# Output projection of an attention layer turned over: the weights stationary and the heads moving, both divided into two parts, and each sequence's sum turned once at its end

### What is the reference?

```python
# x: (32, 256, 128), 32 sequences of 256 tokens
xn = layernorm(x)
# attention: 16 heads of 64, softmax over the queries
q, k, v = (einsum('bld,hdk->bhlk', xn, W) + b for W, b in ((Wq, bq), (Wk, bk), (Wv, bv)))
attn = softmax(einsum('bhqd,bhkd->bhqk', q, k) / 8 + causal_mask, axis=2)
out = einsum('bhqk,bhkd->bhqd', attn, v)
heads = out.transpose(0, 2, 1, 3).reshape(32, 256, 1024)
a = heads @ Wc + bc                                   # the output projection
# experts: 8, of which each token takes 2, and one shared by all
shared = swiglu((xn @ sw1.T + sb1) * (xn @ sw3.T + sb3)) @ sw2.T + sb2
routed = sum(cw[e] * (swiglu((xn @ w1[e].T + b1[e]) * (xn @ w3[e].T + b3[e])) @ w2[e].T + b2[e]) for e in top2)
return x + a + routed + shared
```

### What was edited?

Wc is divided once, at the start, into a high part (ScalarE's copy to fp32r) and a rest (VectorE's subtraction). In each step ScalarE's copy of the heads out of PSUM gives their high part, and VectorE subtracts it from the bank for the rest. The projection is then, for each of the two pairs of heads, three fp32r products of 256 columns with the weights stationary, so that the sum in p_acc has the output features on the partitions. The shared expert's second product is turned over in the same way and stays a float32 product. At the end of a sequence VectorE adds the bias (now one number a partition), TensorE turns the sum with two transposes into the upper half of p_o, and ScalarE copies it to the tile that is stored; this lies two steps later than before, as does the store with addition. The turns of the weights w13 and w2 at the start are moved to other steps. Some tiles now lie in the buffer `raw`. New semaphores are left out below.

```diff
@@ -47,13 +47,13 @@
 def order_of_adds(end):
 
     of_tile, of_seq, n = {}, {}, 0
-    for k in range(DS * end + 3):
+    for k in range(DS * end + 5):
         if Duo(k - 3, end).routed:
             for i in range(2):
                 of_tile[Duo(k - 3, end).r, i] = n
                 n += 1
-        if k % DS == 2 and k > DS:
-            of_seq[k // DS - 1] = n
+        if k % DS == 0 and k >= 2 * DS:
+            of_seq[k // DS - 2] = n
             n += 1
     return of_tile, of_seq
@@ -114,14 +114,14 @@
...
-        wc = sb("wc", [P, PAIRS, P])
+        wc = [sb(f"wc{part}", [P, PAIRS, P], F32R) for part in range(2)]
-        out_bias = sb("out_bias", [P, 3, P])
+        out_bias = sb("out_bias", [P, 3])
@@ -160,18 +160,21 @@
         slots = sb("slots", [P, HALVES * RT, 2], I32)
 
         xT = [sb(f"xT{par}", [P, 2, L], F32R) for par in range(2)]
+        yT = raw[:, 1, 1024 - L:1024]
         yout = [sb(f"yout{par}", [P, KT, P]) for par in range(2)]
 
         qk = sb("qk", [P, 2, 2, L])
-        masked_s = sb("masked_s", [P, 2, 2, SW])
+        masked_flat = sb("masked_s", [P, 4 * SW])
+        masked_s = masked_flat[:, :].rearrange("p (x h l) -> p x h l", x=2, h=2)
+        wc_raw = masked_flat[:, 0:PAIRS * P].rearrange("p (c n) -> p c n", n=P)
         probs = sb("probs", [P, 2, 2, 2, SW])
         neg_max = sb("neg_max", [P, 2, 2, KT])
         denom = sb("denom", [P, 2, KT, 4])
         rdenom = sb("rdenom", [P, 2, KT, 4])
         vs = sb("vs", [P, 2, KT, 2 * P])
-        headsT = sb("headsT", [P, 2, 2 * L])
-
-        xu = sb("xu", [P, 2, 2, P])
+        headsT = [sb(f"headsT{part}", [P, 2, 2 * L], F32R) for part in range(2)]
+
+        xu = raw[:, 0, 0:4 * P].rearrange("p (r i d) -> p r i d", r=2, i=2)
         xuT = [sb(f"xuT{part}", [P, 2, P], F32R) for part in range(2)]
         h3 = sb("h3", [P, 2, 2 * P])
         hgl = sb("hgl", [P, 2, 2 * P])
@@ -179,9 +182,9 @@
         lclip = sb("lclip", [P, 2, P])
         th = sb("th", [P, 2, P])
         tg = sb("tg", [P, 2, P])
-        act_a = sb("act_a", [P, 2, 2, P])
+        act_a = raw[:, 2, 4 * P:8 * P].rearrange("p (r i d) -> p r i d", r=2, i=2)
         aT = sb("aT", [P, 2, 2, P])
-        yu = sb("yu", [P, 2, 2, P])
+        yu = raw[:, 0, 4 * P:8 * P].rearrange("p (r i d) -> p r i d", r=2, i=2)
 
         p_qk, p_v, p_sa, p_sb, p_sk, p_o, p_acc, p_h = [ps(n) for n in
             ("p_qk", "p_v", "p_sa", "p_sb", "p_sk", "p_o", "p_acc", "p_h")]
...
@@ -283,8 +291,8 @@
         out_stored = sem("out_stored")
 
         group_turns = (0, 1, 2, 4, 5, 6, 8, 9, 10, 14, 16, 17, 18, 20, 21)
-        w13_turns = (2, 3, 6, 7, 10, 11, 14, 15)
-        w2_turns = (18, 19)
+        w13_turns = (2, 4, 6, 8, 10, 12, 14, 16)
+        w2_turns = (18, 20)
         max_at, first_at, second_at = (9, 22), (10, 23), (11, 24)
         count_at, place_at, place_second_at = (12, 25), (13, 26), (14, 27)
@@ -326,6 +334,10 @@
             return STATS_FIRST + k if 0 <= k < GROUPS // 2 - STATS_FIRST else None
 
         score_parts = [[(0, 0, 0), (1, 0, 0)], [(0, 1, 0), (1, 1, 0)], [(0, 0, 1), (0, 1, 1)], [(1, 0, 1), (1, 1, 1)]]
+
+        def seq_turned_at(k):
+
+            return k // DS - 1 if k % DS == DS - 1 and DS <= k < LAST + DS else None
 
         def weight_of_tile(t):
             return slots[:, t, 1:2].bitcast(F32)
@@ -371,10 +383,10 @@
             load_w13(E)
             sp.dma_start(sw2_raw, sw2).then_inc(first_raw_in, 16)
             sp.dma_start(gate_raw, gate_w).then_inc(first_raw_in, 16)
-            sp.dma_start(wc[:, :, :], Wc.rearrange("(c p) n -> p c n", p=P)).then_inc(small_in, 16)
+            sp.dma_start(wc_raw, Wc.rearrange("(c p) n -> p c n", p=P)).then_inc(small_in, 16)
             sp.dma_start(gate_bb[:, :], gate_b.rearrange("(a e) -> a e", a=1).to_broadcast([P, E])).then_inc(small_in, 16)
             for k, bias in enumerate((bc, sb2)):
-                sp.dma_start(out_bias[:, k, :], bias.rearrange("(a e) -> a e", a=1).to_broadcast([P, P])).then_inc(small_in, 16)
+                sp.dma_start(out_bias[:, k:k + 1], bias.rearrange("(p a) -> p a", a=1)).then_inc(small_in, 16)
 
             load_x(1)
@@ -581,10 +593,10 @@
                         add_tile(duo(k - 3), i)
                     if scatters_at(1, k):
                         scatter_slots(1, k, i, 1)
-                if k % DS == 2 and k > DS:
-                    add_seq(k // DS - 1)
-
-            for k in range(LAST + 3):
+                if k % DS == 0 and k >= 2 * DS:
+                    add_seq(k // DS - 2)
+
+            for k in range(LAST + 5):
                 dstep(k)
@@ -665,13 +677,21 @@
                 act.wait_ge(av_done, k + 1)
                 if k >= 2:
                     act.wait_ge(wc_done, k - 1)
-                act.activation(headsT[:, k % 2, :], p_o[:, :], ACT.Copy).then_inc(heads_ready, 1)
+                act.activation(headsT[0][:, k % 2, :], p_o[:, :], ACT.Copy).then_inc(heads_hi, 1)
 
             def split_xu(u):
                 act.wait_ge(xuT_done, u.r + 1)
                 act.wait_ge(h_done, 2 * u.n)
                 act.activation(xuT[0][:, :, :].rearrange("p i d -> p (i d)"), p_o[:, L:2 * L], ACT.Copy).then_inc(xuT_hi, 1)
 
+            def copy_y(b, last):
+                if last.routed:
+                    act.wait_ge(aT_ready, last.r + 1)
+                act.wait_ge(y_turned, b + 1)
+                if b >= 2:
+                    act.wait_ge(added, 16 * (adds_of_seq[b - 2] + 1))
+                act.activation(yout[b % 2][:, :, :].rearrange("p t d -> p (t d)"), p_o[:, L:2 * L], ACT.Copy).then_inc(y_ready, 1)
+
             def copy_h3(u, i):
                 act.wait_ge(h_done, 2 * u.n + i + 1)
                 act.activation(h3[:, i, :], p_h[:, 2 * P:4 * P], ACT.Copy).then_inc(h3_ready, 1)
@@ -680,8 +700,10 @@
                 act.wait_ge(g_ready, u.n + 1)
                 act.activation(th[:, :, :], gmin[:, :, :], ACT.Tanh, scale=ALPHA / 2).then_inc(tanh_done, 1)
 
-            def evac_aT(u, other):
+            def evac_aT(u, other, y):
                 act.wait_ge(aT_done, u.r + 1)
+                if y is not None:
+                    act.wait_ge(y_turned, y + 1)
                 if other.routed:
                     act.wait_ge(xuT_lo, other.r + 1)
                 if u.n >= 2:
@@ -717,7 +739,9 @@
                 exps(k, 2)
                 exps(k, 3)
                 if duo(k - 1).routed:
-                    evac_aT(duo(k - 1), duo(k + 1))
+                    evac_aT(duo(k - 1), duo(k + 1), seq_turned_at(k))
+                if seq_turned_at(k) is not None:
+                    copy_y(seq_turned_at(k), duo(k - 1))
                 if at(w13_turns, k) is not None:
                     split_w13(at(w13_turns, k), p_o)
                 if at(w2_turns, k) is not None:
@@ -738,9 +762,10 @@
             for par in range(2):
                 act.activation(xT[par][:, 0, :], xnT[0][:, 0, par * L:(par + 1) * L].bitcast(F32), ACT.Copy).then_inc(first_xT, 1)
             act.wait_ge(small_in, 16 * SMALL)
+            act.activation(wc[0][:, :, :], wc_raw, ACT.Copy).then_inc(wc_hi, 1)
             qk_evac(0, 0)
             qk_evac(0, 1)
-            for k in range(LAST + 1):
+            for k in range(LAST + DS):
                 dstep(k)
@@ -898,6 +923,8 @@
                     pe.wait_ge(wT_lo, w13_before(k + 1))
                 if k in w2_turns:
                     pe.wait_ge(w2T_ready, w2_before(k + 1))
+                if seq_turned_at(k) is not None:
+                    pe.wait_ge(y_ready, seq_turned_at(k) + 1)
                 for x in range(2):
                     for kt in range(KT):
                         for hh in range(2):
@@ -911,14 +938,20 @@
                 if not 0 <= k < LAST:
                     return
                 b, d = divmod(k, DS)
-                pe.wait_ge(heads_ready, k + 1)
+                pe.wait_ge(heads_lo, k + 1)
                 if d == 0 and b:
-                    pe.wait_ge(y_ready, b)
+                    pe.wait_ge(yT_ready, b)
                 for x in range(2):
-                    for tt in range(KT):
-                        ins = pe.matmul(p_acc[:, tt * P:(tt + 1) * P], headsT[:, k % 2, x * L + tt * P:x * L + (tt + 1) * P], wc[:, 2 * d + x, :],
-                                        start=(d == 0 and x == 0 and tt == 0), stop=False, skip_group_check=True)
+                    ins = three(p_acc[:, 0:L], [w[:, 2 * d + x, :] for w in wc], [t[:, k % 2, x * L:(x + 1) * L] for t in headsT],
+                                start=(d == 0 and x == 0), stop=False, skip_group_check=True)
                 ins.then_inc(wc_done, 1)
+
+            def turn_y(b):
+
+                pe.wait_ge(yT_ready, b + 1)
+                for i in range(2):
+                    ins = pe.transpose(p_o[:, L + i * P:L + (i + 1) * P], yT[:, i * P:(i + 1) * P], ident[:, :])
+                ins.then_inc(y_turned, 1)
 
             expert = {}
@@ -965,10 +998,8 @@
             def unit_out(u, k):
```

(43 more changed lines are left out.)

### What does the profiler show before the change?

One profiled execution on the slowest core, in us unless ns is written; L12 is line 12 of the kernel. 1 busy time (PEld: TensorE's weight loads), 2 busy tenths in 40 slices (PEclk: granted clock), 3 DMA queues, 4 the chain that ended last, 5 costly groups with the idle time before them and its releaser, 6 DMA issues.

```text
span 1207.5 us, 29382 instructions
## 1 busy us (share of the span) xinstructions
PE 1118.9 (93%) x9344; PEld 972.3 (81%) x9344; DVE 740.2 (61%) x3358; ACT 854.5 (71%) x3086; POOL 587.0 (49%) x562
## 2 busy tenths in 40 slices
PE   4776887888799999999999999999999999999996
PEld 2665766777688888888888888888888888888885
DVE  5544566546676666666666666666666666666562
ACT  2446545665578787878787878787877878787874
POOL 2311313867236666666666654535554444445532
PEclk8888988998999999999999999999999999999998
DMA  9454330421101222222222222322222222222213
GB/s 235 132 167 140 106 96 6 118 73 32 26 19 28 39 38 40 35 39 31 32 36 37 38 42 34 73 54 41 39 39 39 36 37 39 26 34 39 39 17 86
DMA packets 91297, 68.02 MB, mean 56 GB/s; under 512 B 17822, under 2 KB 84819, under 8 KB 91004
## 3 DMA queue, kind: packets, MB, share of 16 engines
q0 software_dynamic: 38208, 23.38, 15.1%
q1 hardware_dynamic: 44620, 38.57, 10.6%
q10 hardware_dynamic: 8320, 4.19, 1.4%
HBM read 39.45 MB, written 35.01 MB: 62 GB/s over the span
## 4 chain that ended last, share of the span: by engine, by line
PE 81%; DVE 7%; ACT 5%; issue 4%; DMA 1%; SPq 0%; POOLq 0%; ACTq 0%; DVEq 0%
PE p_o L905 13%; PE p_acc L919 8%; PE p_sa L850 8%; PE p_v L751 6%; PE p_h L751 6%; PE p_v L753 4%; PE p_v L752 4%; PE p_sk L855 4%; PE p_h L753 4%; PE p_h L752 4%; ACT probs L657 3%; PE p_qk L978 3%; PE p_qk L751 3%; PE p_sb L850 3%; PE p_qk L752 2%
## 5 line engine op out<-in xcount | busy, mean ns | idle before, releaser
L657 ACT ACTIVATE probs<-masked_s,neg_max 128x256 f32<-128x256 f32 (+1 forms) x1024 | 452.1, 448 | 31.4 <-DVE neg_max L1222 31.4
L559 POOL DMA_INDIRECT sum_dram<-yu,slots x144 | 231.3, 1606 | 273.4 <-DMA sum_dram<-yu,slots 152.9
L645 ACT ACTIVATE qk<-p_qk 128x512 f32<-128x512 f32 x128 | 76.5, 598 | 272.9 <-PE p_qk L753 272.9
L1257 DVE TENSOR_TENSOR hgl<-p_h,h 128x256 f32<-128x256 f32 x208 | 88.3, 425 | 255.8 <-ACT h L677 255.6
L905 PE MATMUL p_o<-probs,vs 128*64 128x256 f32 (+1 forms) x2048 | 197.1, 335 | 3.2 <-DVE vs L1240 3.1
L657 ACT ACTIVATION_READ_ACCUMULATOR probs<-masked_s,neg_max 128x1 f32 x1024 | 198.4, 194 | 0.0
L905 PEld LDWEIGHTS p_o<-probs,vs 128*64 128x64 f32 x2048 | 128.0, 138 | 58.9 <-DVE vs L1240 3.8
L855 PE MATMUL p_sk<-qk 64*128 64x128 f32 x1024 | 173.3, 291 | 0.0
L546 POOL DMA_INDIRECT xu<-xn_dram,slots x144 | 143.6, 997 | 57.6 <-issue 38.0
L535 POOL DMA_INDIRECT slots_dram<-pairs,slot_row x128 | 125.6, 982 | 68.1 <-issue 37.4
L855 PEld LDWEIGHTS p_sk<-qk 64*128 64x128 f32 x1024 | 147.1, 192 | 5.8
(11 more groups left out here) (198 smaller groups left out, 2794.4 us busy)
## 6 DMA issues: line engine op xcount, KB each, us to landing
xnT_dram<-xnT SPq DMA_DIRECT2D x32, 256.0 KB, 2.6
xT<-xnT_dram SPq DMA_DIRECT2D x30, 256.0 KB, 2.7
xg<-in_L_attn_source SPq DMA_DIRECT2D x16, 256.0 KB, 3.1
xs<-in_L_attn_source ACTq DMA_DIRECT2D x8, 512.0 KB, 6.2
xn_dram<-xg SPq DMA_DIRECT2D x16, 256.0 KB, 3.4
sum_dram<-yout POOLq DMA_DIRECT2D x32, 128.0 KB
xu<-xn_dram,slots POOLq DMA_INDIRECT x144
sum_dram<-yu,slots POOLq DMA_INDIRECT x144
```

The source lines that it names most:

```text
L559: pool.indirect_dma_start(out=sum_dram[:, :], out_offset=bass.IndirectOffsetOnAxis(ap=slots[:, 2 * u.r + i, 0:1].bitcast(U32), axis=0), in ...
L657: ins = act.activation(probs[:, k % 2, x, hh, cols], masked_s[:, x, hh, cols], ACT.Exp, bias=neg_max[:, x, hh, kt:kt + 1], scale=-1.0, acc ...
```

### How long did it take before?

| what | us |
|---|---|
| time, median of 3 runs (lowest to highest) | 1213.81 (1205.86 to 1214.72) |
| the profiled execution, its own time | 1209.23 |
| the profiled execution, its span in the trace | 1207.5 |
| TensorE busy | 1118.9 (93%) |
| ScalarE busy | 854.5 (71%) |
| VectorE busy | 740.2 (61%) |
| GpSimd busy | 587.0 (49%) |
| mean granted clock of TensorE | 0.972 |

### Faster or slower?

New time over old: 0.9956, so close to no change.

The change took the kernel from 1213.57 to 1207.87 us (medians of 10 runs each); the ratio is 0.9956, with a 95% interval from 0.9936 to 0.9976. That is a gain of about 5 us, clear of zero and under 1%.

The account below looks back on a forecast made before the run. TensorE's work was taken to bound the full steps, about 8.6 us each. Terms -13.5 + 5 - 2 + 3.5 = -7 us, from runs of 1206 to 1215 us, gave 1204 us, between 1194 and 1215 us.

Parts of the forecast that it names:

- The projection's gain, 0.19 us a step: TensorE's chain in each full step: projection from 0.89 us to about 0.70 us, 19 us over roughly 100 steps.
- the turn's cost, 0.22 us a sequence: TensorE, each sequence: two added transposes, 0.22 us, 5.5 us for 25 sequences.
- Their sum over the full steps, 13.5 us: TensorE in roughly 100 full steps: 19 us from the projection less 5.5 us of transposes, net gain 13.5 us.
- The subtraction hides in VectorE's idle time in the full steps: VectorE, full steps: 0.69 us subtraction fits its 2.06 us wait for ScalarE's copy of h; slack about 0.5 us.
- The strongest way to the other side: Full steps: subtraction late by 0.3 us beyond slack, 100 steps lose 30 us, about 1230 us; chance of slower 0.08.
- Five us for the subtraction in the first 28 steps: First 28 steps, where VectorE has the routing as well: the added subtraction costs 5 us.
- Two us for the division of Wc at the start: Ahead of the first step: dividing Wc costs about 2 us.
- One and a half us at the end: End of the last sequence: subtraction, turn and copy cost about 1.5 us.
- -13.5 + 5 - 2 + 3.5 = -7 us: Full steps -13.5; first 28 steps +5 subtraction, -2 faster projection; +3.5 for dividing Wc and the last sequence's end.

### Why was the prediction right, and where its terms were off?

The prediction was 1204 us, between 1194 and 1215, most likely within 1% of before. Measured: 1207.87 us, from 1213.57, with a ratio of 0.9956 (0.9936 to 0.9976).

**The main cause.** TensorE has no pause in the full steps, so each sets its length by TensorE's work, and the change makes the output projection shorter: 0.89 us as four float32 products in the step before, 0.70 to 0.71 us as six fp32r products of 256 columns after. The 95 full steps took 824.28 us before, the same to 0.01 us in five traces of kernels with the old projection, and 814.51 us after: a gain of 9.77 us (814.75 us in a second trace, with transposes added in three early steps). About 2.5 us of it are lost at the end of the kernel, and the first 28 steps gain nothing that can be told from their own variation. It is the rate of the products that pays: with the projection turned over but kept in float32, the same stretch took 827.28 us and the kernel 1221.79 us, slower than before by 0.5%. The Trainium skill, page "FP8 and Floating Point Precision", section "TensorE Precision Notes", counts a true float32 product as four passes through the array; if each divided product is one pass, the three would be three passes for four, 0.67 us of the 0.89 as an estimate from that page. The trace roughly agrees, with 0.70 to 0.71 us.

**The projection's gain, 0.19 us a step, and the turn's cost, 0.22 us a sequence: right.** The trace shows 0.18 to 0.19 us less, and 0.22 us for the two transposes.

**Their sum over the full steps, 13.5 us: too large.** Measured 9.8 us. The forecast took 100 steps and 25 sequences where there are 95 steps, and 0.54 us a sequence where 0.41 us came (9.77 x 4 / 95). Of the 0.76 us that it counted for four projections, 0.72 came; against that stand the turn, 0.22, and some 0.09 us a sequence (2 us in all). Of these, 1.3 us stand in one place, the step of four that is the second of a sequence, between the last product of its unit (`L1011`) and the scores that open the next step (`L875`). From the start of the one to the start of the other it takes 0.21 us with the old projection, in all 23 such steps of the 95; with the change it takes 0.25 to 0.35 us in 16 of the 23. One of them in the chain of waits, and what TensorE's sequencer does ahead of it, which is to read the numbers of the next unit's two experts (`L962`; shortest, median and longest in ns, then the first and the last start in us):

```profile
797.81 0.17 PE p_qk L1011 x2
797.99 0.04 issue
798.03 0.38 PE p_sa L875
```

```profile
L962 PEldq TENSOR_LOAD <-tile_expert x2: 309/334/359, 796.6 to 797.2; - x2
L962 PEldq SEQ_ASSERT  x2: 18/18/18, 797.1 to 797.8; - x2
```

The trace names no other engine for this wait. In all 16 steps the reading ends 0.17 us before the scores start; with the old projection it ended 0.31 to 0.49 us before them, and with the subtraction added to it 0.18 to 0.38 us. So the shorter projection and the wait for the subtraction used up the time that this reading had, which the forecast left out. This is read from the traces; no run took the reading away. The rest, under 1 us in all, is in differences of some hundredths.

**The subtraction hides in VectorE's idle time in the full steps: right, with a smaller margin.** In the full step at 709 us it ends at 709.82 us and TensorE's load that needs it starts at 710.14: 0.32 us to spare, where about 0.5 us had been put down. In two of the full steps it was under 0.1 us. With the subtraction alone added to the kernel before, VectorE worked 65 us more in the full steps and they took 824.28 us, as without it. The strongest way to the other side, a late subtraction in every step and 1230 us, had this margin against it. What the subtraction does cost in the full steps is its part in the late reading just told.

**Five us for the subtraction in the first 28 steps: wrong.** The subtraction alone gave a ratio of 1.0004 (0.9982 to 1.0025), and moving the turns of the weights 0.9984 (0.996 to 1.0008). What looks like such a cost in the first pair of traces, 4.07 us between the first copy of the heads and the one of index 28, is for the most part the granted clock of TensorE. Three of the first 28 steps have a wait of TensorE for the logits, 2.26 to 2.57 us long, and the clock fell from the 2.4 to the 1.2 GHz level behind 11 of 18 such waits in six traces: in none of three in the first trace of the unchanged kernel, in one of three in its second, in two with the subtraction alone, in two with the float32 projection, in three with the moved turns and in three of the changed kernel. Each fall made its interval 1.3 to 1.6 us longer, beside an execution with the clock kept. With nine transposes put into the wait, which left 1.30 to 1.55 us of it, it never fell (0 of 6), and that gained about 3 us in the kernel before (ratio 0.9977) and no more in the changed one. In the changed kernel the transposes brought the three intervals from 12.14, 12.19 and 11.86 us to 10.70, 10.62 and 10.27, which is 4.6 of the 5.5 us by which they had grown. So it is a loss that both kernels have, and no run shows that the change adds to it. The Trainium skill, page "TensorE: Matmul & The Clock Gate", section "What's actually happening", says that activity releases the throttle, and that the number of products at the low clock at a kernel's start varies between runs of one kernel. The traces show a like variation in the midst of a kernel, with intervals of 10.23 and 11.84 us for the same work in two executions of the kernel before. Whether the slightly longer waits of the changed kernel (2.5 for 2.3 us) make a fall more likely is open: it fell in all 4 waits over 2.4 us and in 7 of the 14 shorter ones.

**Two us for the division of Wc at the start: not seen.** The first copy of the heads comes at 48.18 us in the changed kernel and at 46.71 to 49.29 us in five traces with the old projection.

**One and a half us at the end: about 1 us too small.** From ScalarE's copy of the heads of index 123 (of 0 to 127) to the end it took 37.54 to 39.15 us with the old projection and 41.02 to 41.59 us with the turned one, 2.7 us more on average. In the first pair the way from ScalarE's last copy of the heads to the last store with addition grew from 3.37 to 4.15 us; the subtraction, the turn and the copy behind it lie on that way now. (It took 2.7 to 4.2 us in five traces with the old projection and 4.1 to 4.3 us in three with the turned one.) The rest is in that store. Timeline before, then after:

```profile
1189.22 1.27 POOL L565 DMA_DIRECT2D sum_dram<-yout  x1 [2.19 <-DMA sum_dram<-yu,slots]
1192.65 0.51 SPq L414 DMA_DIRECT2D out<-sum_dram  x1
...
1200.35 1.20 POOL L565 DMA_DIRECT2D sum_dram<-yout  x1 [9.86 <-DVE yout L1290]
1203.62 0.49 SPq L414 DMA_DIRECT2D out<-sum_dram  x1
```

```profile
1189.11 1.28 POOL L577 DMA_DIRECT2D sum_dram<-yout  x1 [3.20 <-ACT yout L693]
...
1192.51 0.51 SPq L426 DMA_DIRECT2D out<-sum_dram  x1
...
1195.90 0.38 ACT L693 ACTIVATE yout<-p_o 128x256 f32<-128x256 f32 x1 [2.86 <-PE p_o L953]
1196.58 1.22 POOL L577 DMA_DIRECT2D sum_dram<-yout  x1 [6.19 <-ACT yout L693]
...
1201.35 0.49 SPq L426 DMA_DIRECT2D out<-sum_dram  x1
```

The copy of 1920 KB to the output waits for the additions that GpSimd issues one by one, the one of the last sequence but one included. That addition lies two steps later than before and now waits for ScalarE's copy of the turned sum, so the big copy started at about 1192.6 us in both kernels, although the steps around it had come 5 us earlier. It landed at 1201.56 us before and at 1200.37 us after. The last addition was issued at 1200.35 us before, with 1.2 us of the big copy to go, and the last copy to the output followed 3.3 us later; after, it was issued at 1196.58 us, with 3.8 us to go, and the last copy followed 4.8 us later. In five traces with the old projection there were 1.2 to 3.6 us to go and the last copy followed after 3.3 to 3.8 us; in three with the turned one 3.8 to 6.0 us and 4.8 to 6.2 us. In all eight it started behind the landing of the big copy. So TensorE came 4.55 us earlier to the last copy of the heads, and the kernel ended 2.5 us earlier. That the big copy holds the last addition up is what these rows suggest; no run took the big copy away or started it earlier.

**The sum and the number.** The terms were -13.5 + 5 - 2 + 3.5 = -7 us. Those measured are -9.8 in the full steps, +2.7 at the end, and nothing certain before step 28: the two kernels with added transposes, whose clock held in the three waits, differ there by 0.6 us (299.49 and 298.93 us from copy 0 to 28). That makes about -6.5 us, beside -5.7 us in the medians. The total came out near because two wrong terms, the gain of the full steps, too large by 3.7 us, and the 5 us for the subtraction, which were not there, pulled in opposite directions. That is luck. The number given, 1204 us, missed by 4 us for another reason: it was counted from runs of 1206 to 1215 us, whose middle, 1210.5 us, lies 3.3 us under their median, 1213.81 us; from that the sum gives 1206.8 us.

### What carries over to other kernels?

Where TensorE is never idle, a change of the product's form is worth what the chain of waits shows for it times the steps, and work on another engine is free as long as it ends before TensorE asks for it; look up both moments in one step of the timeline, and in the steps of each kind. Look also for what had just enough time before: here the reading of two numbers by TensorE's sequencer, which had 0.14 to 0.32 us to spare, took back 1.3 us. Count the parts of a product, not its orientation: three fp32r products of 256 columns replaced float32 ones at 0.8 of their time, while turning the operands over gave 0.02 us a step. Before a difference of some us between two traces is explained, take a second trace of the same kernel and cut both at the same instructions: the stretch where TensorE is never idle repeated to 0.01 us (0.24 us in the changed kernel), and the one where it waits differed by 5.6 us.

### What did the runs show of the hardware?

The granted clock of TensorE fell after waits of 2.26 to 2.57 us between stretches of dense work, in 11 of 18 such waits and in some executions of a kernel but not in others; a wait of 1.30 to 1.55 us at the same place never cost it (0 of 6). One such fall stretched an interval from 10.23 to 11.84 us. One microsecond of useless transposes put into three such waits made the kernel before faster, 1212.39 us for 1215.28 (ratio 0.9977, 0.9958 to 0.9996).
